# Graph attention and two GCN layers on one core: six batches written out in each turn of the attention loops

### Which function is being tuned?

```python
N_NODES = 6250; HIDDEN_DIM = 256; NUM_HEADS = 8; HEAD_DIM = 32
Q = (node_features @ Wq.T + bq).reshape(-1, NUM_HEADS, HEAD_DIM)
K = (node_features @ Wk.T + bk).reshape(-1, NUM_HEADS, HEAD_DIM)
V = (node_features @ Wv.T + bv).reshape(-1, NUM_HEADS, HEAD_DIM)
src, tgt = edges[:, 0], edges[:, 1]           # 206,250 edges
scores = einsum('ehd,egd->ehg', Q[src], K[tgt]) * scale
attn = softmax(scores, axis=-1)               # heads against heads, for each edge
msg = einsum('ehg,egd->ehd', attn, V[tgt]).reshape(-1, HIDDEN_DIM)
msg = msg + edge_emb[edge_types]
messages = segment_sum(msg @ Wo.T + bo, src, num_segments=N_NODES)
x = layernorm(x + messages)
```

### Which lines change?

In the streams of GpSimd, ScalarE, VectorE and TensorE the loop over 36 batches becomes a loop of 6 turns, each with six batches written out. SyncE keeps its loop. The work, its order on each engine and the semaphore values stay as they are. `BPL` is the number of batches in a turn; `NWO`, which goes, was not used.

```diff
-        NWO = 4
+        BPL = 6
+        LOOPS = (NBT - 2) // BPL
+        assert LOOPS * BPL == NBT - 2
@@ gpsimd
                 body(0, first=True)
-                with pool.Fori(1, NBT - 1) as i:
-                    body(i)
+                with pool.Fori(0, LOOPS) as o:
+                    for b in range(BPL):
+                        body(o * BPL + (b + 1))
                 body(NBT - 1, last=True)
@@ scalar
-                with act.Fori(1, NBT - 1) as i:
-                    body(i)
+                with act.Fori(0, LOOPS) as o:
+                    for b in range(BPL):
+                        body(o * BPL + (b + 1))
@@ vector
-                with dve.Fori(1, NBT - 1) as i:
-                    body(i)
+                with dve.Fori(0, LOOPS) as o:
+                    for b in range(BPL):
+                        body(o * BPL + (b + 1))
@@ tensor
-                with pe.Fori(1, NBT - 1) as i:
-                    body(i)
+                with pe.Fori(0, LOOPS) as o:
+                    for b in range(BPL):
+                        body(o * BPL + (b + 1))
```

### What does the profiler show before the change?

The page is one execution under the profiler, slowest core; times in us unless marked ns, Lnnn a source line. Parts: engine busy times, 40 slices in busy tenths (PEclk is TensorE's granted clock), DMA queues, the critical chain, the costliest instruction groups (busy, mean ns, idle before and its releaser), DMA issues. The chain is left out here.

```text
span 10372.6 us, 205563 instructions
## 1 busy us (share of the span) xinstructions
PE 5684.2 (55%) x66314; PEld 4863.7 (47%) x66314; DVE 5553.1 (54%) x14353; ACT 4192.8 (40%) x11148; POOL 7118.9 (69%) x7462
## 2 busy tenths in 40 slices
PE   6754444443677777777766654444444544444443
PEld 4444444443676776666655543333333333333332
DVE  7865555564777777777765543333333333333333
ACT  1265555554788888888866630000000000000001
POOL 0077777777777777777765527777777577777775
PEclk6555555555889889988987765555555555555555
DMA  2232222221777766776788942222222222222222
GB/s 88 81 110 97 104 99 104 99 101 66 216 205 205 206 206 205 205 205 206 206 166 153 152 96 52 53 53 52 53 53 52 51 52 52 53 52 53 52 53 53
DMA packets 470357, 1145.96 MB, mean 110 GB/s; under 512 B 179895, under 2 KB 224019, under 8 KB 443557
## 3 DMA queue, kind: packets, MB, share of 16 engines
q0 software_dynamic: 357888, 873.78, 33.1%
q1 hardware_dynamic: 110024, 259.95, 6.9%
q10 hardware_dynamic: 1949, 4.33, 0.1%
HBM read 1100.92 MB, written 39.84 MB: 110 GB/s over the span
## 5 line engine op out<-in xcount | busy, mean ns | idle before, releaser
L1498 POOL DMA_INDIRECT arena<-h_tab,arena x3232 | 3060.0, 947 | 1059.7 <-issue 973.5
L1576 PE MATMUL psum<-arena 128*128 128x128 f32 x6464 | 1673.2, 441 | 2398.8 <-DMA arena<-h_tab,arena 1727.3
L1576 PEld LDWEIGHTS psum<-arena 128*128 128x128 f32 x6464 | 1439.3, 328 | 2632.8 <-issue 2632.8
L960 ACT ACTIVATE arena<-arena,sortbuf 128x256 f32<-128x256 f32 x4864 | 2002.5, 494 | 554.3 <-PE psum L1149 548.0
L646 POOL DMA_INDIRECT recs<-arena x1616 | 1585.2, 981 | 928.7 <-issue 495.8
L1544 DVE TENSOR_SCALAR arena<-iota,arena,keepbuf 128x128 f32<-128x128 f32 x3232 | 1115.8, 364 | 1668.8 <-PE psum L1576 1233.6
L1137 PE MATMUL psum<-arena 128*128 128x128 f32 x9728 | 1478.9, 316 | 713.5 <-DVE arena L1041 505.1
L1137 PEld LDWEIGHTS psum<-arena 128*128 128x128 f32 x9728 | 1382.1, 225 | 886.8 <-issue 706.1
L1508 ACT ACTIVATE arena<-keepbuf 128x8 int32 x404 | 84.1, 208 | 3980.3 <-PE psum L1576 3930.4
L940 POOL DMA_INDIRECT sortbuf<-kv_tab,sortbuf x1216 | 1158.5, 953 | 446.8 <-issue 340.8
L940 POOL DMA_INDIRECT keepbuf<-kv_tab,sortbuf x912 | 865.5, 949 | 293.7 <-issue 261.3
(11 more groups left out here) (267 smaller groups left out, 8241.2 us busy)
## 6 DMA issues: line engine op xcount, KB each, us to landing
arena<-r_row SPq DMA_DIRECT2D x101, 1024.0 KB
arena<-node_row SPq DMA_DIRECT2D x101, 1024.0 KB
arena<-h_tab,arena POOLq DMA_INDIRECT x3232, 2.5
recs<-arena POOLq DMA_INDIRECT x1616
sortbuf<-kv_tab,sortbuf POOLq DMA_INDIRECT x1216
keepbuf<-kv_tab,sortbuf POOLq DMA_INDIRECT x912
kv_tab<-arena SPq DMA_DIRECT2D x49, 256.0 KB, 2.0
q_tab<-arena SPq DMA_DIRECT2D x49, 128.0 KB, 1.9
```

The costliest lines, as they stand in the source:

```text
L960: last = nc.scalar.activation(em[par][:, :, :, u, :], w4, ACT.Copy, scale=um[:, u:u + 1])
L1498: nc.gpsimd.indirect_dma_start(rows_in[t], None, h_tab[layer], bass.IndirectOffsetOnAxis(ap=idx[u][:, t % GE:t % GE + 1], axis=0)).then_in ...
L1576: nc.tensor.matmul(PS[t // GE][:, 0:P], ohw[t % 4], rows_in[t], start=t % GE == 0, stop=t % GE == GE - 1).then_inc(s_mm, 1)
```

### How long did it take before?

| | us |
|---|---|
| time before, median of 3 runs (10336.9 to 10358.5) | 10352.9 |
| the profiled execution's own time | 10374.4 |
| its span in the profile | 10372.6 |
| TensorE busy | 5684.2 (55%) |
| VectorE busy | 5553.1 (54%) |
| ScalarE busy | 4192.8 (40%) |
| GpSimd busy | 7118.9 (69%) |
| GpSimd, the 2128 K and V gathers (L940) | 2024.0 |

### What was expected?

GpSimd was taken to pace the first 31 batches and TensorE's edge to be on the path in the slow ones; five edges of 11.7 us gave 58 us, trimmed to 50, hence 10,303 us, range 10,282 to 10,338.

### Did it help?

About level: a run takes 0.18% less time than it did.

The changed kernel takes 10,327.6 us (median of 20 runs, 10,312.7 to 10,339.6) against 10,347.6 us before (20 runs, 10,330.0 to 10,360.6): ratio 0.9982, 95% interval 0.9976 to 0.9988. It is faster by 20 us, where 50 were forecast. The direction and the range held, the size did not: a gain of 0.18% lies just inside the band of 0.2% to which the forecast gave a chance of 0.11, while it gave 0.85 to a larger gain.

What follows compares the result with a forecast made beforehand.

Steps and rivals of the forecast that it cites:

- the band of 0.2%: Whole kernel: within 0.2% of the old time, chance 0.11; faster by more 0.85, slower 0.04.
- the first thirty-one batches pay nothing: Attention stage before about 5240 us: GpSimd sets the pace, so removing TensorE's 3.99 us edge stall gains nothing.
- the ring of gathered groups: Attention stage, fast batches: eight gathered groups held ready absorb TensorE's stall of 3.99 us at the loop's edge.
- five slow edges: Attention stage from about 5240 us: edges with TensorE stalls of 11.24 and 10.87 us are on the path; five go.
- 11.7 us for an edge: Slow batches: one edge's worth, 114.9 us from edge to edge less 103.2 with no jump; five times gives 58 us.
- the forecast's term: Slow batches of the attention stage: the gain claimed for each removed edge, 11.7 us.
- 99 us of DMA work in a batch: Slow batches: 0.86 of 115 us is DMA work, leaving little below 103 us; part of why 58 became 50 us.

Runs made afterwards that it cites:

- the paired runs: On one chip, the kernel before with no edit against it with only TensorE's loop unrolled by six: 10,370.9 us against 10,348.4, ratio 0.9978.

### Why the size was missed, and the direction held

**Main cause of the outcome.** TensorE's loop has an edge after each batch, where the engine jumps back for the next turn and stalls for its instructions. Only in the last seven batches of the attention stage is that stall on the path, 10 to 12 us each time; five such edges went, and the kernel gained 20 us. With TensorE's loop alone unrolled it is 22.5 us faster, on one chip, and these seven batches are 23.8 us shorter. The batches are slow because their records are padding, and every gather reads one row of the K and V table 128 times over: with the padding spread over 101 rows, and nothing else changed, the kernel before falls from 10,344.9 to 10,154.8 us, and the seven batches take 85.7 us each, against 101 to 117 in every profile with the old padding. The change is worth no more than about 20 us because these batches are then bound by the DMA engines. Where three quarters of the value products were left out as well, so that TensorE's matmuls had no stall on issue, a slow batch still took 107.5 us against 108.6 in the changed kernel, with the gather queue at 99.7%.

**Right: the first thirty-one batches pay nothing.** The forecast said that GpSimd's pace, 81 gathers in 100 us, sets them and that the ring of gathered groups absorbs an edge of 4 us. Taken at one point inside a batch, the matmuls of `nodes`, the time from the first to the 30th batch is 2477 us before and 2481 after. With the padding spread, so that all 38 batches are of this kind, the unrolled kernel's attention stage ends 2.4 us from the other's.

**Right: five slow edges, on TensorE, seen by GpSimd through the ring.** The forecast said that five of the six slow edges would go, and that GpSimd's waits of 10.4 us behind them were waits for TensorE. All five stalls went, and the one at the start of the last turn stayed, at 12.53 us. The Trainium skill says in "Runtime: NRT & Kernel Launch", section "Instruction fetch mechanics", that a taken branch breaks the sequential prefetch of instructions when its target is outside the window held; the trace agrees, with 3.4 to 6.1 us on issue at two thirds of the edges of the fast batches before. The same section says that the cost of fetching the next block of straight code is mostly hidden. In the fast batches it is, with no stall of 2 us or more on issue between edges; in the slow ones straight code still stalled 162 us in 600 us. "DMA: Bandwidth & Descriptors" of the Trainium skill, section "Issuing engines are not separate DMA queues", has the DMAs that ScalarE, SyncE or GpSimd start run on the same 16 engines and interleave. The profile counts the instruction queues as a share of the same 16 engines, and it fits that TensorE's mid-batch stalls appear only where these engines are 82% busy or more, and vanish when its instructions are under half as many. That instruction fetches wait behind gather packets is the likely reason, and no run shows it by itself.

**Wrong: 11.7 us for an edge.** The forecast took this from the time between the first scores of two batches, one of them with no edge before it (103.2 against 114.9 us). Both ends of that interval lie at the edge, so it measures where the stall falls, not the pace. Read at the `nodes` matmuls, the interval without an edge in it was 5933.05 to 6049.81, 116.8 us, no shorter than its neighbours (112 to 117). That was in the trace before, and by it alone an edge would have been worth nothing. The timed 20 us over five edges are 4 us each, a third of the forecast's term; on the chip of the paired runs the seven batches give 23.8 / 5 = 4.8. The rest of the stall was not idle time to be won: as the 56 us at the five edges went, the stalls in straight code grew from 126 to 162 us in the same 600 us, and on the chip of the paired runs from 136 to 166.

**Wrong: 99 us of DMA work in a batch.** The forecast multiplied a share of 0.86 by 115 us and saw room down to 99. Two things were off. The share was that of one stretch of 100 us; from 5300 to 5900 us the same trace has 0.89, which gives 102 us by the same product. And the packets do not keep their length when the queue fills. On one chip the gather queue had 27,544 packets at 90.7% of 16 engines over 600 us before, 0.316 us each; with TensorE's loop unrolled it had 28,529 at 98.8%, 0.332 us each. The same packets of a batch (27,544 x 115.3 / 600 = 5,290) at 0.332 us make an estimate of 5,290 x 0.332 / 16 = 110 us. The room was 5 us in a batch, not 16, and a batch used 3.4 of them (23.8 / 7). The 47 us between the profiles of the kernel before and the changed one are this gain and, probably, a difference between chips that was not known.

**What stays open.** Why one row is slower to gather than many; why the kernel took 26 us more on one chip than on another; and whether some of the 20 us is the placement of the code. With only the first thirty batches unrolled the kernel took 0.9992 of the time before, an interval that includes 1 and half the gain. And behind the attention stage the same code took from 4282 to 4302 us in the eight profiles, a spread as large as the gain.

### What carries over to other kernels?

Before a stall is priced, take the length of a turn at a point in mid-turn, in several neighbouring turns, and ask which shared resource is nearly full: here a stall of 11 us was worth 4, because the DMA engines were already 89% busy with the stalls and had little room left without them. A busy share below 1 overstates the room left: the mean packet took 0.316 us at 90.7% and 0.332 us at 98.8%. And where a stage is slow only in its last batches, look at the data: 190 us lay in the address of the padding, nearly ten times what the loops gave.

### What did the runs show of the hardware?

- Gathers in which all partitions name one row ran at 150 to 163 GB/s with the DMA engines 82 to 101% busy over stretches of 100 us; the same gathers over 38 rows each, 101 in all, ran at 201 to 206 GB/s and about 70%.
- TensorE's instruction stream stalled at a loop's edge by 3.4 to 6.1 us with the DMA engines 70% busy, and by 8.8 to 12.7 us with them 82% busy and more. In the second case it also stalled at places without any branch, by up to 7.5 us.
- The mean gather packet took 0.316 us with the gather queue at 90.7% of the 16 engines and 0.332 us at 98.8%, on one chip and for the same gathers.
- The same kernel took 10,344.9 us (15 runs) and 10,370.9 us (19 runs) on two chips, a difference larger than the change's.
